# Routing arithmetic, statistics and TensorE order changed in the attention rounds of a two-layer attention and mixture-of-experts kernel

### Which function is being tuned?

```python
def _moe(x, Wg, W1, b1, W2, b2):                  # layer 1
    logits = xf @ Wg
    vals, idx = top_k(softmax(logits), 2)
    w = vals / (sum(vals) + 1e-09)
    for k in range(2):
        oh = one_hot(idx[:, k], E)
        pos = cumsum(oh, axis=0) - 1 + counts
        keep = (oh == 1) & (pos < CAPACITY)       # 256
        counts = counts + sum(keep)
        combine = combine + w[:, k] * keep
    for e in range(E):
        out = out + combine[:, e] * (gelu(xf @ W1[e] + b1[e]) @ W2[e] + b2[e])
...
x = x + _L0_xattn_ref(_layernorm(x), ctx, ...)
x = x + _L0_ffn_ref(_layernorm(x), ...)
x = x + _L1_xattn_ref(_layernorm(x), ctx, ctx, masks, ...)
x = x + _L1_ffn_ref(_layernorm(x), ...)
```

### What was edited?

Layer 1 on VectorE: the router's logits are read from PSUM in place and not copied; the two picks' places in an expert's region are made by signed matrices on TensorE (`upper`, `lower` = -`upper`, ones and minus ones, and a start value in `sign`), so that `slot` is one instruction and the four small ones of `sides` and `slots` go; regions are 4096 rows instead of 768, and rows over the limit land outside the window that is read. The round has a new order (`second_iteration`): the residual and its moments come early, the guess is made earlier on ScalarE, `newton` and the normalised rows come before the last reduction, and the fresh norm is that of block i+4, at the round's end. Layer 0: TensorE sums the one-hot rows of all earlier blocks of the half (VectorE's `tally` and `running` go), the sums' transposes come ahead of the rows', the router's product moves to the next round, and the fresh moments move behind `slots`. In both layers epsilon is added inside other instructions and `variance` goes.

```diff
-UP1 = 2 * CAP
-REG1 = 3 * CAP
+UP1 = TOK
+REG1 = 2 * TOK
...
-    keep_warm(PG, 2)
+    keep_warm(PG, 1 if L == 0 else 2)
...
 def o_transpose(L, b):
     n = B * L + b
+    if L == 0:
+        after_read("PM")
+        keep_warm(PM, 3)
     pe.wait_ge(sem.oT_ok, n + 1)
...
-    if not (L == 0 and b == B - 1):
+    if L == 1:
...
-        if b == SPLIT or b == 0:
-            before = m.s2z[:, 0, :]
-        else:
-            before = m.s2[:, (b + 2) % 3, 0, :]
         mm(o[0], m.upper[:], oh[0][0], start=True, stop=False, skip_group_check=True)
         mm(o[0], m.upper[:], oh[0][1], start=False, stop=False, skip_group_check=True)
+        for t in range(2 * (b - b % SPLIT), 2 * b):
+            for k in range(2):
+                mm(PG[:, 64:64 + w].rearrange("p (t e) -> p t e", t=QT), m.onesb[:],
+                   m.oh[:, t, k, :].unsqueeze(1).broadcast_to([P, QT, E0N]), start=False, stop=False, skip_group_check=True)
         for k in range(2):
             mm(o[1], m.upper[:], oh[1][k], start=False, stop=False, skip_group_check=True)
-            mm(o[1], m.onesb[:], oh[0][k], start=False, stop=False, skip_group_check=True)
-        wait(pe, sem.sum_ok, b)
-        mm(o[0], m.onesb[:], before, start=False, stop=True, skip_group_check=True)
-        mm(o[1], m.onesb[:], before, start=False, stop=True, skip_group_check=True).then_inc(sem.rank_ps, 1)
+            i = mm(o[1], m.onesb[:], oh[0][k], start=False, stop=(k == 1), skip_group_check=True)
+        i.then_inc(sem.rank_ps, 1)
         return
-    o = [PG[:, 64 + t * w:64 + (t + 1) * w] for t in range(QT)]
-    oh = [m.oh[:, 2 * b + t, :, 0:EN[L]] for t in range(QT)]
-    before = m.s2[:, (b + 2) % 3, :, 0:EN[L]] if b else m.s2z[:, :, 0:EN[L]]
-    mm(o[0], m.upper[:], oh[0], start=True, stop=False, skip_group_check=True)
-    mm(o[0], m.onesb[:], before, start=False, stop=True, skip_group_check=True)
-    mm(o[1], m.upper[:], oh[1], start=False, stop=False, skip_group_check=True)
-    mm(o[1], m.onesb[:], m.s1[:, n % 2, :, 0:EN[L]], start=False, stop=True, skip_group_check=True).then_inc(sem.rank_ps, 1)
+    for k, (before, ones) in enumerate(((m.upper, m.onesb), (m.lower, m.minus))):
+        o = [PG[:, 64 + t * w + k * E1N:64 + t * w + (k + 1) * E1N] for t in range(QT)]
+        s2 = m.s2[:, (b + 2) % 3, k, :] if b else m.sign[:, k, :]
+        mm(o[0], before[:], m.oh[:, 2 * b, k, 0:E1N], start=(k == 0), stop=False, skip_group_check=True)
+        mm(o[0], ones[:], s2, start=False, stop=True, skip_group_check=True)
+        mm(o[1], before[:], m.oh[:, 2 * b + 1, k, 0:E1N], start=False, stop=False, skip_group_check=True)
+        i = mm(o[1], ones[:], m.s1[:, b % 2, k, :], start=False, stop=True, skip_group_check=True)
+    i.then_inc(sem.rank_ps, 1)
 
 def counts(h):
 
     after_read("PG")
     read["PG"] = (sem.cnt_ok, h + 1)
-    pe.wait_ge(sem.sum_ok, HALVES[h][1])
-    mm(PG[:, 0:E0N], m.onesb[:], m.s2[:, (HALVES[h][1] - 1) % 3, 0, :]).then_inc(sem.cnt_ps, 1)
+    pe.wait_ge(sem.oh_ok, HALVES[h][1])
+    tiles = range(2 * HALVES[h][0], 2 * HALVES[h][1])
+    for t in tiles:
+        for k in range(2):
+            i = mm(PG[:, 0:E0N], m.onesb[:], m.oh[:, t, k, :], start=(t == tiles[0] and k == 0),
+                   stop=(t == tiles[-1] and k == 1), skip_group_check=True)
+    i.then_inc(sem.cnt_ps, 1)
...
 def order(L):
-    o = [(scores_T, 0, 0), (scores, 1, 0), (scores, 1, 1), (xn_transpose, 2), (scores_T, 0, 1), (q_product, 2), (scores, 1, 2)]
+    o = [(scores, 1, 0), (scores, 1, 1), (xn_transpose, 2), (scores_T, 0, 1), (q_product, 2), (scores, 1, 2)]
     if L == 0:
-        o += [(att_transpose, -1), (scores_T, 0, 2), (ranks, -2), (first_half, -2), (scores, 1, 3), (project, -1)]
-    else:
-        o += [(scores_T, 0, 2), (ranks, -2), (scores, 1, 3)]
-    return o + [(scores_T, 0, 3), (max_transpose, 1), (values, 0), (xl_transpose, -1), (o_transpose, 0), (router, -1)]
+        return [(scores_T, 0, 0), (router, -2)] + o + [
+            (att_transpose, -1), (scores_T, 0, 2), (ranks, -2), (first_half, -2), (scores, 1, 3), (project, -1),
+            (scores_T, 0, 3), (max_transpose, 1), (values, 0), (o_transpose, 0), (xl_transpose, -1)]
+    return [(scores_T, 0, 0)] + o + [(scores_T, 0, 2), (ranks, -2), (scores, 1, 3), (scores_T, 0, 3), (max_transpose, 1),
+                                     (values, 0), (xl_transpose, -1), (o_transpose, 0), (router, -1)]
 
 steps(0, order(0), end=0)
 second_keys()
 steps(0, order(0), first=0, end=B)
+router(0, 6)
...
-def logits(L, b):
-    E = EN[L]
-    dve.wait_ge(sem.lg_ps, B * L + b + 1)
-    lg, src = m.lg[:, 2 * b:2 * b + 2, 0:E], PG[:, 0:2 * E].rearrange("p (t e) -> p t e", t=QT)
-    at["logits"] = mark(copy(lg, src) if L else tt(lg, src, m.bgs[:].unsqueeze(1).broadcast_to([P, QT, E]), ALU.add))
+def logits(b):
+    dve.wait_ge(sem.lg_ps, b + 1)
+    src = PG[:, 0:2 * E0N].rearrange("p (t e) -> p t e", t=QT)
+    at["logits"] = mark(tt(m.lg[:, 2 * b:2 * b + 2, :], src, m.bgs[:].unsqueeze(1).broadcast_to([P, QT, E0N]), ALU.add))
+
+def routed(L, b, t):
+    return PG[:, t * E1N:(t + 1) * E1N] if L else m.lg[:, 2 * b + t, :]
...
+def tally(b):
+    before = m.s2[:, (b + 2) % 3] if b else m.sign
+    need(at["hot"])
+    at["tally"] = mark(tt(m.s1[:, b % 2], before[:], m.oh[:, 2 * b, :, 0:E1N], ALU.add))
+
+def running(b):
+    need(at["tally"])
+    tt(m.s2[:, b % 3], m.s1[:, b % 2], m.oh[:, 2 * b + 1, :, 0:E1N], ALU.add).then_inc(sem.oh_ok, 1)
...
-def sides(b, part):
-    n, rk = B + b, m.rk[:, 2 * b:2 * b + 2, :]
-    if part == 0:
-        need(at["ranks"])
-        ts(m.ro[:, n % 2], rk, float(CAP), float(SKIP), ALU.is_ge, ALU.mult)
-        at["side"] = mark(tt(m.rb[:, n % 2], rk, m.side[:, 0, :, :], ALU.mult))
-    else:
-        need(at["side"])
-        at["side"] = mark(tt(m.rb[:, n % 2], m.rb[:, n % 2], m.side[:, 1, :, :], ALU.add))
-
 def slots(L, b):
-    n, tiles = B * L + b, slice(2 * b, 2 * b + 2)
-    dst, idx = m.slot[:, tiles, :], m.i8[:, tiles, 0:2]
-    if L == 0:
-        need(at["ranks"])
-        stt(dst, idx, float(REG0), m.rk[:, tiles, :], ALU.mult, ALU.add).then_inc(sem.slot_ok, 1)
-    else:
-        need(at["side"])
-        then(stt(m.slf[:, n % 2], idx, float(REG1), m.rb[:, n % 2], ALU.mult, ALU.add))
-        tt(dst, m.slf[:, n % 2], m.ro[:, n % 2], ALU.add).then_inc(sem.slot_ok, 1)
+    tiles = slice(2 * b, 2 * b + 2)
+    need(at["ranks"])
+    stt(m.slot[:, tiles, :], m.i8[:, tiles, 0:2], float([REG0, REG1][L]), m.rk[:, tiles, :], ALU.mult,
+        ALU.add).then_inc(sem.slot_ok, 1)
...
-def variance(L, i):
-    v, p = halves(i), (i + 3) % 2
-    need(max(at["add mean"] if on(i - 1) else 0, at["fresh mean"] if on(i + 3) else 0))
-    ts(m.ve[:, v, p, :], m.mv[:, v, p, :, 1], EPS, None, ALU.add).then_inc(sem.var_ok, 1)
+    mean_variance(1, B * L + b)
 
 def newton(L, i):
     v, p = halves(i), (i + 3) % 2
-    ve, g, u, tv, r = (x[:, v, p, :] for x in (m.ve, m.g, m.u, m.t, m.rs))
+    g, u, tv, r = (x[:, v, p, :] for x in (m.g, m.u, m.t, m.rs))
     dve.wait_ge(sem.guess_ok, 12 * L + i + 4)
-    then(tt(u, g, g, ALU.mult))
-    then(stt(tv, u, -0.5, ve, ALU.mult, ALU.mult))
+    then(stt(u, g, -0.5, g, ALU.mult, ALU.mult))
+    then(stt(tv, m.mv[:, v, p, :, 1], EPS, u, ALU.add, ALU.mult))
     then(stt(r, tv, 1.5, g, ALU.add, ALU.mult))
...
-    act.wait_ge(sem.var_ok, 12 * L + i + 4)
-    fn(m.ln[:, v, p, :], m.ve[:, v, p, :], ACT.Ln).then_inc(sem.a_step, 1)
+    act.wait_ge(sem.var_ok, 2 * B * L + min(i + 4, B) + max(i, 0))
+    fn(m.ln[:, v, p, :], m.mv[:, v, p, :, 1], ACT.Ln, bias=m.eps[:, 0:1]).then_inc(sem.a_step, 1)
...
 def order(L):
-    return [(weights, 0, 0), (xnT, 2), (weights, 0, 1), (q_high, 2)] + ([(attT, -1)] if L == 0 else []) + [
-        (q_middle, 2), (weights, 0, 2), (weights, 0, 3), (maxima, 1), (guess, None), (sums, 0), (xlT, -1), (normal, 3)]
+    if L == 1:
+        return [(weights, 0, 0), (xnT, 2), (weights, 0, 1), (guess, None), (q_high, 2), (q_middle, 2), (weights, 0, 2),
+                (weights, 0, 3), (maxima, 1), (sums, 0), (xlT, -1), (normal, 3)]
+    return [(weights, 0, 0), (xnT, 2), (weights, 0, 1), (q_high, 2), (attT, -1), (q_middle, 2), (weights, 0, 2),
+            (weights, 0, 3), (maxima, 1), (guess, None), (sums, 0), (xlT, -1), (normal, 3)]
```

More of the change, by code:

```diff
@@ L64, in tensors @@
     m.upper = sb("upper", [P, P], BF16)
+    m.lower = sb("lower", [P, P], BF16)
+    m.minus = sb("minus", [P, P], BF16)
+    m.sign = sb("sign", [P, 2, E1N], BF16)
     m.upperf = sb("upperf", [P, P])
@@ L110, in tensors @@
     m.mv = sb("mv", [P, 2, 2, QT, 2])
-    m.ve = sb("ve", [P, 2, 2, QT])
+    m.eps = sb("eps", [P, 1])
     m.ln = sb("ln", [P, 2, 2, QT])
@@ L138, in tensors @@
     m.oh = sb("oh", [P, NT, 2, E0N], BF16)
-    m.s1 = sb("s1", [P, 2, 2, E0N], BF16)
-    m.s2 = sb("s2", [P, 3, 2, E0N], BF16)
+    m.s1 = sb("s1", [P, 2, 2, E1N], BF16)
+    m.s2 = sb("s2", [P, 3, 2, E1N], BF16)
     m.rt = sb("rt", [P, 2, QT, 2, E0N])
@@ L143, in tensors @@
```

(227 more changed lines are left out.)

10 lines of the change are left out of this document (1 added, 9 removed).

### What does the profiler show before the change?

The page is one execution under the profiler, slowest core; times in us unless marked ns, Lnnn a source line. Parts: engine busy times, 40 slices in busy tenths (PEclk is TensorE's granted clock), DMA queues, the critical chain, the costliest instruction groups (busy, mean ns, idle before and its releaser), DMA issues.

```text
span 379.9 us, 7615 instructions
## 1 busy us (share of the span) xinstructions
PE 263.6 (69%) x2100; PEld 194.2 (51%) x2100; DVE 239.9 (63%) x962; ACT 182.0 (48%) x507; POOL 155.9 (41%) x183
## 2 busy tenths in 40 slices
PE   2417539888876999778989768878788522999200
PEld 1305326665553887677878434545444211899200
DVE  6857837888887676765777468988887750011161
ACT  2122426666544666555678346555655220655050
POOL 8931000344444640335700477144435562145460
PEclk9857969999999999999999989999999855999855
DMA  5274994647593344325534436334453002211191
GB/s 131 57 126 102 203 237 118 192 147 214 149 267 127 100 116 105 103 65 146 149 91 117 119 84 201 99 113 118 119 154 111 31 30 69 64 36 35 60 262 44
DMA packets 70745, 45.74 MB, mean 120 GB/s; under 512 B 8801, under 2 KB 67182, under 8 KB 70704
## 3 DMA queue, kind: packets, MB, share of 16 engines
q1 hardware_dynamic: 66416, 37.62, 38.7%
q0 software_dynamic: 3584, 7.18, 6.3%
q10 hardware_dynamic: 704, 0.46, 0.5%
HBM read 21.93 MB, written 15.62 MB: 99 GB/s over the span
## 4 chain that ended last, share of the span: by engine, by line
PE 38%; DVE 32%; issue 8%; DMA 7%; SPq 6%; ACT 5%; POOL 2%; DVEq 0%; ACTq 0%; POOLq 0%
PE ps L759 8%; PE ps L768 7%; DVE mx L947 5%; PE ps L827 4%; PE ps L836 3%; SPq L413 3%; DVE x L955 3%; DVE xl L1153 3%; DVE st L960 2%; PE ps L749 2%; PE ps L565 2%; PE ps L668 1%; DMA qst<-ql 1%; DVE x L1122 1%; PE ps L583 1%
## 5 line engine op out<-in xcount | busy, mean ns | idle before, releaser
L1645 POOL DMA_INDIRECT xs<-xl,slot x32 | 32.1, 1002 | 62.2 <-DVE slot L1107 54.9
L1571 ACT ACTIVATE hT<-ps,b 128x128 f32<-128x128 f32 x124 | 38.7, 364 | 24.2 <-PE ps L759 24.0
L1672 POOL DMA_INDIRECT hT<-ys,yrow x32 | 32.2, 1007 | 40.8 <-DVE yb L1342 23.1
L1659 POOL DMA_INDIRECT xs<-xl,slot x32 | 31.6, 988 | 41.1 <-DVE slot L1111 33.8
L947 DVE TENSOR_REDUCE mx<-ps 128x8 bf16<-128x512 f32 x64 | 43.0, 681 | 7.9 <-PE ps L583 7.7
L1516 ACT ACTIVATE pT<-ps 128x512 f32<-128x512 f32 x64 | 37.1, 593 | 20.9 <-PE ps L618 20.1
L759 PE MATMUL ps<-xbT,w1b 128*128 128x128 f32 x248 | 40.0, 284 | 6.5 <-ACT xbT L1460 4.3
L768 PE MATMUL ps<-w,hT 128*128 x248 | 40.3, 285 | 0.6 <-ACT hT L1571 0.3
L759 PEld LDWEIGHTS ps<-xbT,w1b 128*128 128x128 f32 x248 | 32.7, 192 | 12.0 <-issue 5.8
L583 PE MATMUL ps<-kst,qst 128*128 128x128 bf16 x256 | 25.0, 230 | 15.3 <-DVE kst L875 7.4
L768 PEld LDWEIGHTS ps<-w,hT 128*128 128x128 f32 x248 | 32.5, 191 | 3.8 <-issue 3.2
(11 more groups left out here) (220 smaller groups left out, 611.0 us busy)
## 6 DMA issues: line engine op xcount, KB each, us to landing
w<-in_L_ffn_W SPq DMA_DIRECT2D x24, 256.0 KB
xb<-xs SPq DMA_DIRECT2D x62, 64.0 KB, 2.3
ys<-yb SPq DMA_DIRECT2D x14, 256.0 KB, 2.3
qst<-qh SPq DMA_DIRECT2D x48, 64.0 KB, 2.7
qst<-qm SPq DMA_DIRECT2D x32, 64.0 KB, 2.7
xs<-hT SPq DMA_DIRECT2D x4, 512.0 KB, 5.3
w<-in_L_ffn_W SPq DMA_DIRECT2D x16, 128.0 KB
ys<-hT SPq DMA_DIRECT2D x4, 512.0 KB, 6.1
```

What stands on the lines that cost most here:

```text
L1571: i = fn(m.h0[:, J % 2, g * P:(g + 1) * P], [PT_[0], PT_[1], PO][J % 3][:, g * P:(g + 1) * P], ACT.Relu, bias=m.b1_0[:, bass.ds(e, 1), g])
L1645: pool.indirect_dma_start(xs0[b // SPLIT], bass.IndirectOffsetOnAxis(ap=m.slot[:, 2 * b + t, k:k + 1], axis=0), m.xl[:, b % 2, 0, t, 0:D], ...
L1659: pool.indirect_dma_start(xs1, bass.IndirectOffsetOnAxis(ap=m.slot[:, 2 * b + t, k:k + 1], axis=0), xl[:, k, t, :], None, bounds_check=E1N ...
L1672: pool.indirect_dma_start(m.yl[:, b % 4, k, t, :], None, ys0[b // SPLIT], bass.IndirectOffsetOnAxis(ap=m.yrow[:, 2 * b + t, k:k + 1], axis=0),
```

### What were the times without the change?

| | |
|---|---|
| time, median of 3 runs (lowest, highest) | 385.14 us (383.43, 389.31) |
| profiled execution, time | 381.76 us |
| profiled execution, span | 379.9 us |
| PE, DVE, ACT, POOL busy, share of the span | 69%, 63%, 48%, 41% |
| chain that ended last | PE 38%, DVE 32%, issue 8%, DMA 7% |

### What happened to the run time?

Change in run time: +3.8%.

The changed kernel takes 399.42 us (median of 4 runs, 398.06 to 400.19) against 384.69 us before; the ratio is 1.0375, with a 95% interval of 1.0322 to 1.0428. It is slower by about 14.7 us, where 12 us less were forecast.

A forecast was written before the change was run, and what follows sets the result against it. The prediction took VectorE and TensorE as both nearly full, with layer 1's chain of waits almost wholly through VectorE's list. Savings of 7.7 + 0.7 + 3.5 = 11.9 us gave about 373 us, between 365 and 382.

The forecast's parts named there:

- Layer 1's new order: Layer 1's rounds: guess, rows and sums' transposes ready before VectorE asks; wait for the sums 0.54 us a round.
- The six instructions: Layer 1's rounds on VectorE: logits' copy, epsilon's addition and four of slot arithmetic go, 1.0 us a round.
- The 0.7 us behind the very last block: Layer 1, behind the very last block: shorter arithmetic saves 0.7 us.
- the sum: Whole kernel: 7.7 us for layer 1's rounds, 0.7 behind the last block, 3.5 in layer 0; 11.9 us saved.
- TensorE as the next limit: Layer 1's rounds: TensorE, with 9.3 us of work a round, soon takes over as the limit.
- Layer 0, 3.5 us forecast: Layer 0's rounds: tally, running sum and epsilon's addition go; 0.5 us for each of seven rounds, 3.5 us saved.
- The stated way to a slower kernel: TensorE limits layer 0, eight rounds stretch 1.5 us each, layer 1 gives 3 us; about 394 us; slower by over 2%: 0.07.

### Why was the prediction wrong?

The measured outcome is 399.42 us against 384.69, and its main cause is the new order of VectorE's list in layer 1. It puts the last reduction of the score maxima, and the reading of the ranks, at the end of the round. TensorE's list has the maxima's transposes, the values, the rows' transposes and the sums' transposes behind that reduction, in this order, and VectorE's next round begins with the reciprocal of the sums. So 4.7 us of TensorE's work stand between the end of one round and the start of the next, in the round read from the trace, and VectorE has only 1.6 us of work in that time. VectorE waits 23.8 us at this point over layer 1 (3.8 before), TensorE 17.9 us for VectorE's ranks and maxima (3.7 before). With the last reduction, the ranks and the slots put back ahead of the mending of the guess and of the normalised rows, and nothing else, the kernel took 383.62 us.

Point by point:

- **Layer 1's new order was booked as a gain.** The prediction said that with the new order the guess, the rows and the sums' transposes would be ready before VectorE asks, and took 0.54 us a round for it. For the rows this holds: TensorE's wait for them, 9.3 us in all before, fell to 0.5. For the sums it fails. Their transposes do not depend on the rows alone: on TensorE's list they come behind the maxima's transposes, which wait for the last reduction, and that had moved to the end. The wait for the sums grew from 0.54 to 3.2 us a round. This is the step that turned the sign.
- **What had stood behind the reduction was not looked at.** In the kernel before, the residual, the moments, the normalised rows, the weighted sum of the previous layer's rows and the fresh moments followed the last reduction, 5.15 us from the end of the reduction (256.89) to the next reciprocal in one round, nearly all of it VectorE's work:

```profile
256.29 0.60 DVE mx L947
256.89 0.33 DVE x L1122
...
262.04 0.25 DVE rec L999
```

  It looked like the load of a full engine, and it was also the cover of TensorE's chain. The prediction let the chain run almost wholly through VectorE's list. That held for this round; in the last four, whose reciprocals start at 271.83 to 298.13 us, VectorE already waited 0.9 to 1.0 us there for TensorE's transposes.
- **The six instructions, 1.0 us a round.** They went, as forecast, and gave nothing: with VectorE's old order put back and the shorter arithmetic kept, the kernel took 385.29 us (ratio 0.9992, 0.9954 to 1.0030), and six of its rounds took 57.8 us together, against 58.0 before. VectorE met ScalarE's guess and TensorE's query product earlier: in one round compared it waited 0.9 us for these two, against 0.2. VectorE was busy for 18.10 of 20 us before (250 to 270 us), and still a shorter list did not shorten the round, for the chain passes through other engines within it.
- **The 0.7 us behind the very last block.** They did not come: from the last reciprocal to the first product of layer 1's experts it took 23.7 us, against 23.4 before. With the reduction, the ranks and the slots put back it took 22.2.
- **The clock was not in the sum.** TensorE stood idle for 2.8 us of a round, its granted clock fell to a mean of 0.64 behind that, and fourteen of the values' products took 1.81 us, where all sixteen had taken 1.07. With ten more products that no output needs (fillers) in this wait in each round the clock stayed at 1.00 and the kernel took 394.19 us. So the clock is worth about 7 us (2 to 12 by the intervals), about half of the loss, and it is a consequence: with the reduction, the ranks and the slots put back it stayed at 1.00 (230 to 290 us) without these fillers.
- **The buffer of ranks.** A little under half of the loss was won back (392.04 us) when only the ranks and slots were put ahead of the rows. The fillers and the maxima's transposes write the PSUM bank that the ranks are read from, so a late reading of the ranks also holds up the fillers. Earlier slots also took away a wait of 2.4 us for the scatter; the two were not tried apart.
- **TensorE as the next limit.** The prediction gave it 9.3 us of work a round and expected it to take over. It did not; from 260 to 280 us it was busy for 13.97 us instead of 16.96. What bounds a round is the loop through both engines, not the busy time of either.
- **Layer 0, 3.5 us forecast, none found.** Its rounds did become shorter, at first by as much as forecast: from the second to the sixth reciprocal four rounds took 36.1 us against 38.7, and at the sixth VectorE was 2.7 us ahead (100.54 against 103.24). Part of the gain was spent on the way: the wait moved from the reciprocal to the logits (3.8 us over five blocks, none before), because the router now comes in the next round. The round with the counts and the table then took 14.7 us instead of 12.2, and in it TensorE was idle for 3.5 us, waiting for VectorE, and left at half its clock:

```profile
core 0: us, PE busy (x) PEld busy (x) DVE busy (x) ACT busy (x) POOL busy (x), PEclk, DMA share, GB/s
112.00:116.00 4.00, 0.60 (x6) 0.29 (x5) 3.76 (x15) 0.73 (x2) 2.11 (x3) 0.88 0.71 262
116.00:125.00 9.00, 7.49 (x49) 4.65 (x51) 4.17 (x25) 2.56 (x6) 2.49 (x3) 0.50 0.22 62
```

  Before, the same stretch ran at 1.00. In the traces with this same layer 0 its experts began between 125.5 and 127.3 us, against 124.6 before, so it gave nothing back and cost one to three microseconds. What of that is the clock, and what the table's slower round, was not tried alone.
- **The stated way to a slower kernel.** It named TensorE's repeated sums and the late router in layer 0, with layer 1 still giving 3 us. Its 394 us lies near the 399.42 by luck: the loss came from layer 1, by the order. The repeated sums themselves are small: in the round with most of them, twelve products took 0.45 us together.

Still open: why the kernel with the good order gains only 0.5% although VectorE is busy for 229.3 us in it instead of 239.9. Its trace shows four rounds in the middle of 9.9 to 10.3 us against 9.9 to 10.9 before, and longer ones at the end (9.8 and 8.96 us for the last two, against 8.9 and 7.0). There no fresh rows are left to stand behind the last reduction, a likely reason that was not tried.

### What carries over to other kernels?

Before moving a step in one engine's list, find what the other engines' lists have behind the result of every step that it passes, and how much work stays behind that step to cover their chain; a producer at the end of a round and its far consumer at the start of the next make a serial loop. Work that a full engine does between a producer and its consumer can be cover, and taking it out may then give only a wait, as the six instructions did here. Count the busy time of both engines after the change, in the stretch that grew: when both fall while it grows, as here from 260 to 280 us, look for a loop between them first.

### What was not expected of the hardware?

The granted clock of TensorE fell within a pipeline in which TensorE is busy for 14 to 17 of 20 us (240 to 280 us): to a mean of 0.64 behind an idle 2.8 us in a round of layer 1, and to 0.50 for nine microseconds behind an idle 3.5 us in layer 0. Rounds of the kernel before had idle stretches of 0.7 and 1.1 us on TensorE and kept 1.00. At the lower level the sixteen products of the values took 1.93 us (layer 0) instead of 1.07, so one wait was paid for a second time right behind it.
